# A mixture-of-experts front: two phases over sixteen batches turned into one loop of sixteen steps

**Trace summary.** The page is one execution under the profiler, slowest core; times in us unless marked ns, Lnnn a source line. Parts: engine busy times, 40 slices in busy tenths (PEclk is TensorE's granted clock), DMA queues, the critical chain, the costliest instruction groups (busy, mean ns, idle before and its releaser), DMA issues. The chain is left out here.

```text
span 1366.9 us, 37870 instructions
## 1 busy us (share of the span) xinstructions
PE 1256.7 (92%) x13002; PEld 1019.9 (75%) x13002; DVE 946.7 (69%) x3015; ACT 777.5 (57%) x2178; POOL 722.1 (53%) x813
## 2 busy tenths in 40 slices
PE   2999999997989997799999999999999997989996
PEld 1666666666976887687788878888887876976886
DVE  4888888885575457677777777777777764475456
ACT  1888888885435321566666666666666664435320
POOL 4555555543024210687777777777777763115210
PEclk9999999996799998899999999999999997799998
DMA  5000000000001302000000000000000000001202
GB/s 137 7 1 0 0 0 0 0 1 17 1 24 55 91 18 82 0 2 2 1 0 1 0 1 0 1 0 1 0 0 0 0 1 17 1 24 48 88 28 65
DMA packets 31654, 24.57 MB, mean 18 GB/s; under 512 B 3803, under 2 KB 29948, under 8 KB 31548
## 3 DMA queue, kind: packets, MB, share of 16 engines
q1 hardware_dynamic: 29020, 20.16, 5.1%
q10 hardware_dynamic: 2528, 3.15, 0.9%
HBM read 21.00 MB, written 2.29 MB: 17 GB/s over the span
## 5 line engine op out<-in xcount | busy, mean ns | idle before, releaser
L1473 ACT ACTIVATE b_prob<-b_S,b_shift 128x256 f32<-128x256 f32 x512 | 237.3, 481 | 197.7 <-DVE b_shift L1539 197.7
L1276 POOL TENSOR_TENSOR b_prob<-b_prob,b_r_sum 128x512 f32<-128x512 f32 x256 | 261.0, 1041 | 132.2 <-DVE b_r_sum L1546 131.9
L1539 DVE TENSOR_REDUCE b_shift<-b_S 128x2 f32<-128x512 f32 x256 | 158.8, 681 | 68.0 <-PE b_S L1353 67.8
L233 POOL TENSOR_TENSOR a_prob<-a_prob,a_shift 128x256 f32<-128x256 f32 (+1 forms) x128 | 103.3, 828 | 119.1 <-DVE a_shift L510 119.1
L1362 PE MATMUL b_K<-identity,b_prob 128*128 128x128 f32 x1024 | 133.7, 277 | 10.1 <-ACT b_v L1460 4.5
L1362 PEld LDWEIGHTS b_K<-identity,b_prob 128*128 128x128 f32 x1024 | 111.6, 141 | 24.4 <-issue 10.2
L1377 PE MATMUL b_K<-b_prob_t,b_v 128*64 128x256 f32 x1024 | 124.7, 385 | 1.7 <-DVE b_prob_t L1551 1.7
L315 PE MATMUL a_K<-identity,a_prob 128*128 128x128 f32 x768 | 116.2, 278 | 6.8 <-DVE a_o L528 6.8
L1473 ACT ACTIVATION_READ_ACCUMULATOR b_prob<-b_S,b_shift 128x1 f32 x512 | 108.4, 212 | 3.0 <-issue 3.0
L510 DVE CUSTOM_DVE_ANT_0 a_prob<-a_S,a_bias 128x256 f32<-128x256 f32 x256 | 107.5, 420 | 0.0
L1377 PEld LDWEIGHTS b_K<-b_prob_t,b_v 128*64 128x64 f32 x1024 | 68.4, 136 | 50.0 <-issue 20.6
(11 more groups left out here) (222 smaller groups left out, 3322.2 us busy)
## 6 DMA issues: line engine op xcount, KB each, us to landing
f_w_w_in<-wg SPq DMA_DIRECT2D x32, 128.0 KB, 2.2
f_w_w_in<-wu SPq DMA_DIRECT2D x32, 128.0 KB, 2.2
f_w_w_down<-wd SPq DMA_DIRECT2D x32, 128.0 KB, 2.1
out<-tokens SPq DMA_DIRECT2D x1, 2048.0 KB, 8.7
a_bias<-a_bias_by_distance SPq DMA_DIRECT2D x32, 32.0 KB
a_bias<-a_bias_by_distance ACTq DMA_DIRECT2D x32, 32.0 KB
b_w_in<-b_wqk SPq DMA_DIRECT2D x1, 768.0 KB, 5.1
b_w_in<-b_wv SPq DMA_DIRECT2D x1, 512.0 KB
```

The costliest lines, as they stand in the source:

```text
L233: last = nc.gpsimd.tensor_tensor(two, two, shift[:, GH * (g % 2):GH * (g % 2) + 2, t:t + 1].broadcast_to([128, 2, cols.stop - cols.start]) ...
L1276: nc.gpsimd.tensor_tensor(prob[at][:, :, :], prob[at][:, :, :], r, ALU.mult).then_inc(s["scaled"], 1)
L1473: last = nc.scalar.activation(prob[at][:, t, :], S[i][:, N * t:N * t + N], ACT.Exp, bias=shift[:, at, t:t + 1], accum_out=total[:, at, t:t ...
L1539: nc.vector.tensor_reduce(shift[:, at, :], S[i][:, :].rearrange("p (t k) -> p t k", t=NH), AX.X, ALU.max, negate=True).then_inc(s["mx"], 1)
```

**Old kernel.**

| | before |
|---|---|
| time, median of 3 runs | 1363.15 us (1361.47 to 1364.08) |
| the profiled execution: time / span | 1368.66 us / 1366.9 us |
| mean granted clock of TensorE | 0.953 |
| busy share of the span: PE, PEld, DVE, ACT, POOL | 92%, 75%, 69%, 57%, 53% |
| first front: first load issued, gather's first instruction | 321.82 us, 397.73 us |
| second front: gather's first instruction | 1220.38 us |

**Computes.**

```python
def _L0_ffn_ref(hidden_states, gate_w, Wg, Wu, Wd, Ws_g, Ws_u, Ws_d):
    cap = int(s * F_C / e)                                   # 32
    logits = jnp.einsum('bsd,ed->bse', hidden_states, gate_w)
    scores = jax.nn.softmax(logits, axis=-1).transpose(0, 2, 1)
    topk_w, topk_idx = jax.lax.top_k(scores, cap)
    ...                                                      # 16 experts on their own tokens
    gs = jnp.einsum('bsd,fd->bsf', hidden_states, Ws_g)
    us = jnp.einsum('bsd,fd->bsf', hidden_states, Ws_u)
    shared = jnp.einsum('bsf,df->bsd', jax.nn.gelu(gs, approximate=False) * us, Ws_d)
    return out + shared

x = x + attn_a(_layernorm(x)); x = x + ffn(_layernorm(x))
x = x + attn_b(_layernorm(x)); x = x + ffn(_layernorm(x))
```

**Modification.** The front becomes one loop of sixteen steps (and two more to drain it). At step t the loop does the shared expert of batch t and, until the eight pairs of batches are through, the turning and splitting of pair t+1; `arriving` and `complete` say which pair or which four batches belong to a step. GpSimd norms the odd pairs in two passes and ScalarE the even ones. Turned pairs share one bank `T`. Logits are made for four batches at a time, one batch in each group of 32 columns of the array, in fp32 with the gate as the resting operand, copied, and turned back with the identity. The shared expert's output is copied from one bank `Y` by ScalarE, pair by pair, and added to `x` by GpSimd; GpSimd also makes `of_expert`. The softmax sits at steps 8 and 9, and the search for the greatest, two pieces a step, in steps 10 to 15.

```diff
--- before.py
+++ after.py
@@ -644,12 +644,13 @@
 
     sb = lambda name, shape, dt=F32: ctx.enter_context(nc.sbuf_tensor(tag + name, shape, dt))
     bank = lambda name: ctx.enter_context(nc.psum_tensor(tag + name, [128, 512], F32))
-    C = 2 * F + E
+    LANE = 128 // BQ
+    C, SPLIT = 2 * F + LANE, 2 * F
     TWO, TILES = 2, 2 * NH
     PAIRS = NB // TWO
     ROUNDS = CAP // 8
...
+    SOFTMAX, WEIGH, SEARCH = 8, 9, 10
+    w_in, w_hi, w_lo = sb("w_in", [128, C]), sb("w_hi", [128, SPLIT], F32R), sb("w_lo", [128, SPLIT], F32R)
...
     hid = [sb(f"hid{u}", [128, FT, N]) for u in range(2)]
+    shared = [sb(f"shared{u}", [128, TILES, D]) for u in range(2)]
+    lt = sb("lt", [128, N])
...
+    of_pair = lambda p: slice(TILES * p, TILES * p + TILES)
+
+    def arriving(t):
+
+        return [p for p in (t + 1,) if p < PAIRS]
+
+    def complete(t):
+
+        return [q for q in range(NQ) if 2 * q + 1 in arriving(t - 1)]
 
...
     @blk.gpsimd
     def _(pool):
@@ -688,8 +700,9 @@
         nc.gpsimd.memset(consts[:, 2:3], -1.0).then_inc(s["ready"], 1)
         pool.wait_ge(s["ready"], 1)
         four = lambda c: consts[:, c:c + 1].broadcast_to([128, TILES])
-        for p in range(PAIRS):
-            tiles = slice(TILES * p, TILES * p + TILES)
+
+        def deviations(p):
+            tiles = of_pair(p)
             pool.wait_ge(s["mv"], p + 1)
...
+        def norm(p):
+            tiles = of_pair(p)
+            nc.gpsimd.tensor_tensor(xn_all[:, tiles, :], x[:, tiles, :], mv[:, tiles, 0:1].broadcast_to([128, TILES, D]),
+                                    ALU.subtract).then_inc(s["xc"], 1)
+            pool.wait_ge(s["xc"], p // 2 + 1)
+            nc.gpsimd.tensor_tensor(xn_all[:, tiles, :], xn_all[:, tiles, :],
+                                    rstd[:, 1, tiles].rearrange("p (t a) -> p t a", a=1).broadcast_to([128, TILES, D]),
+                                    ALU.mult).then_inc(s["xnp"], 1)
+
+        def add(p):
+            tiles = of_pair(p)
+            pool.wait_ge(s["yc"], p + 1)
+            nc.gpsimd.tensor_tensor(x[:, tiles, :], x[:, tiles, :], shared[p % 2][:, :, :], ALU.add).then_inc(s["xadd"], 1)
+
+        added = 0
+        for p in range(0, PAIRS, 2):
+            deviations(p)
+            deviations(p + 1)
+            norm(p + 1)
+            if p >= 4:
+                add(added)
+                added += 1
...
+        for p in range(added, PAIRS - 1):
+            add(p)
+        for g in range(NG):
+            pool.wait_ge(s["placed"], g + 1)
+            nc.gpsimd.tensor_tensor(of_expert[:, g, :, :],
+                                    token[:, g, :].rearrange("p (a c) -> p a c", a=1).broadcast_to([128, E, CAP]),
+                                    owns[:, :].rearrange("p (e a) -> p e a", a=1).broadcast_to([128, E, CAP]), ALU.mult)
+        add(PAIRS - 1)
 
     @blk.scalar
     def _(act):
-        def norm(b):
-            act.wait_ge(s["rstd"], b // TWO + 1)
...
+        def gelu(b):
             act.wait_ge(s["gg"], b + 1)
             need(act, s["hid"], b - 1)
             nc.scalar.activation(act_g[b % 2][:, :, :], G[b % 2][:, :].rearrange("p (t s) -> p t s", t=FT),
                                  ACT.Gelu).then_inc(s["gel"], 1)
-            if b == EXP_SLOT:
+
+        def copy_logits(q):
+            act.wait_ge(s["lgt"], q + 1)
+            need(act, s["lg"], q)
+            nc.scalar.copy(lt[:, :], LT[:, 0:N]).then_inc(s["ltc"], 1)
+
+        def copy_y(p):
+            act.wait_ge(s["y"], TWO * p + 2)
+            need(act, s["xadd"], p - 1)
+            nc.scalar.copy(shared[p % 2][:, :, :], Y[:, :].rearrange("p (t d) -> p t d", t=TILES)).then_inc(s["yc"], 1)
+
+        norm(0)
+        for p in arriving(0):
+            if p % 2 == 0:
+                norm(p)
+        act.wait_ge(s["w_loaded"], 64)
+        nc.scalar.copy(w_hi[:, :], w_in[:, 0:SPLIT]).then_inc(s["split"], 1)
+        high(0)
+        for t in range(NB + 2):
+            if t >= 3 and t % 2 == 1:
+                copy_y((t - 3) // 2)
+            if t < NB:
+                gelu(t)
+            for p in arriving(t):
+                high(p)
+            for p in arriving(t + 1):
+                if p % 2 == 0:
+                    norm(p)
+            for q in complete(t):
+                copy_logits(q)
+            if t == SOFTMAX:
                 act.wait_ge(s["low"], 1)
                 nc.scalar.activation(low[:, :, :], low[:, :, :], ACT.Exp).then_inc(s["exped"], 1)
+            if t == WEIGH:
+                act.wait_ge(s["turned"], 1)
+                nc.scalar.copy(left[0][:, :, :], T[:, :].rearrange("p (g n) -> p g n", g=NG)).then_inc(s["left0"], 1)
+        act.wait_ge(s["listed"], 1)
+        nc.scalar.copy(entry[:, :, :, :], L[:, 0:2 * NQ * E].rearrange("p (k q e) -> p k q e", k=2, q=NQ))
 
     @blk.vector
     def _(dve):
@@ -741,9 +813,11 @@
                 last = nc.vector.bn_aggr(mv[:, TILES * p + t, :], stat[:, p % 2, t, :])
             last.then_inc(s["mv"], 1)
 
-        def low_x(b):
-            dve.wait_ge(s["xth"], b + 1)
-            nc.vector.tensor_tensor(xt_lo[:, b, :], Y[b % 2][:, 0:N], xt_hi[:, b, :].bitcast(F32), ALU.subtract).then_inc(s["xtl"], 1)
+        def low_x(p):
+            dve.wait_ge(s["xth"], p + 1)
+            two = slice(TWO * p, TWO * p + TWO)
+            nc.vector.tensor_tensor(xt_lo[:, two, :], T[:, :].rearrange("p (b n) -> p b n", b=TWO), xt_hi[:, two, :].bitcast(F32),
+                                    ALU.subtract).then_inc(s["xtl"], 1)
 
...
-        def add(b):
-            dve.wait_ge(s["y"], b + 1)
-            tiles = slice(NH * b, NH * b + NH)
-            nc.vector.tensor_tensor(x[:, tiles, :], x[:, tiles, :], Y[b % 2][:, 0:N].rearrange("p (t d) -> p t d", t=NH),
-                                    ALU.add).then_inc(s["xadd"], 1)
-
...
+        def shifted():
...
+        for p in [0] + arriving(0) + arriving(1):
+            stats(p)
         dve.wait_ge(s["split"], 1)
-        nc.vector.tensor_tensor(w_lo[:, :], w_in[:, :], w_hi[:, :].bitcast(F32), ALU.subtract).then_inc(s["split"], 1)
-        for p in range(PAIRS):
-            if p + 2 < PAIRS:
-                stats(p + 2)
-            low_x(TWO * p)
-            low_x(TWO * p + 1)
-        for b in range(NB):
-            routing(b)
-            hidden(b)
-            if b > 0:
-                add(b - 1)
...
+        low_x(0)
+        for t in range(NB):
+            for p in arriving(t + 2):
+                stats(p)
+            if t == WEIGH:
+                weighted()
+            hidden(t)
+            for p in arriving(t):
+                low_x(p)
+            if t == SOFTMAX:
+                shifted()
+            if t >= SEARCH:
+                search(2 * (t - SEARCH))
+                search(2 * (t - SEARCH) + 1)
 
     @blk.tensor
     def _(pe):
-        def turn(b):
-            pe.wait_ge(s["xn"], b + 1)
-            need(pe, s["xtl"], b - 1)
+        def turn(p):
+            pe.wait_ge(s["xnp"] if p % 2 else s["xna"], p // 2 + 1)
+            need(pe, s["xtl"], p)
+            for t in range(TILES):
+                last = nc.tensor.transpose(T[:, 128 * t:128 * t + 128], xn_all[:, TILES * p + t, :], ident[:, :])
+            last.then_inc(s["xt"], 1)
+
+        def logit(q):
+            pe.wait_ge(s["xtl"], 2 * q + 2)
+            need(pe, s["ltc"], q)
+            for k, xt in enumerate((xt_hi, xt_lo)):
+                for j in range(BQ):
+                    last = nc.tensor.matmul(LT[LANE * j:LANE * j + LANE, 0:N], w_in[:, 2 * F:C], xt[:, BQ * q + j, :].bitcast(F32),
+                                            start=(k == 0), stop=(k == 1))
+            last.then_inc(s["lgt"], 1)
+
+        def turn_logits(q):
+            pe.wait_ge(s["ltc"], q + 1)
+            of_lane = ident[:, :].rearrange("p (j r) -> p j r", r=LANE)[:, :, 0:E]
             for half in range(NH):
-                last = nc.tensor.transpose(Y[b % 2][:, 128 * half:128 * half + 128], xn_all[:, NH * b + half, :], ident[:, :])
-            last.then_inc(s["xt"], 1)
-
-        def logit(b):
-            pe.wait_ge(s["xtl"], b + 1)
-            for half in range(NH):
-                at, rows, cols = E * (NH * b + half), slice(128 * half, 128 * half + 128), slice(2 * F, C)
-                nc.tensor.matmul(L[:, at:at + E], xt_hi[:, b, rows], w_hi[:, cols], start=True, stop=False)
-                nc.tensor.matmul(L[:, at:at + E], xt_lo[:, b, rows], w_hi[:, cols], start=False, stop=False)
-                last = nc.tensor.matmul(L[:, at:at + E], xt_hi[:, b, rows], w_lo[:, cols], start=False, stop=True)
+                at = BQ * E * (NH * q + half)
+                last = nc.tensor.matmul(L[:, at:at + BQ * E], lt[:, 128 * half:128 * half + 128], of_lane, start=True, stop=True)
             last.then_inc(s["lg"], 1)
 
...
         def down(b):
             pe.wait_ge(s["hid"], b + 1)
-            need(pe, s["xadd"], b - 1)
+            if b % TWO == 0:
```

(162 more changed lines are left out.)

**Estimate beforehand.** GpSimd was taken to limit the early steps: last pair near 351 us, nine steps of 2.3 us, 2 to 3 us wait, 4 us tail, end near 380 us. 17 us earlier, 34 over both passes: 1329 us, range 1312 to 1345.

**After the run.** The edit saved 1.5% of the run time.

| | before | after |
|---|---|---|
| time, median of 4 runs | 1363.02 us (1361.47 to 1364.08) | 1343.19 us (1341.27 to 1346.36) |
| ratio of times, 95% interval | | 0.9849 (0.9824 to 0.9875) |
| the profiled execution: time / span | 1368.66 / 1366.9 us | 1341.27 / 1339.1 us |
| mean granted clock | 0.953 | 0.977 |
| first front, first load to gather's first instruction | 321.82 to 397.73: 75.9 us | 322.19 to 386.58: 64.4 us |

The kernel is 19.8 us faster by the medians. The two fronts together are 151.9 - 128.8 = 23.1 us shorter. The ratio's interval is 17 to 24 us of 1363 us, so the fronts can account for the gain. (The two profiled executions differ by 27.8 us of span: the stretch between the fronts, which nothing changed, was 746.7 us in one and 741.6 us in the other.

The account below looks back on a forecast made before the run.

Parts of the forecast that it names:

- The first phase disappears: Front of the mixture stage: the change removes as a phase the turning of tokens and making of logits.
- the logits cost about 5 us a front: Logits as 32 wide matmuls in four column groups: under 1.5 us a quad, about 5 us in all.
- 28 to 30 records in 5 us: First phase before: by this count logits and transposes fill the 26 us before the first shared-expert matmul.
- The clock is up after a few microseconds: TensorE in the merged front: 43 us at full clock, plus about 3 us while the clock is still low.
- GpSimd limits the early steps: Early loop steps: GpSimd needs 6.2 to 7.5 us for two pairs; last pair near 351 us, TensorE alone at step 6.
- 2.15 us a batch for the shared expert: Second phase before: TensorE busy 5.00 of 5 us at clock 1.00, 20 records a batch, about 2.15 us each.
- the forecast's 34 us for the shared expert: Shared expert's part of TensorE's full-clock sum for a front, 34 + 9 = 43 us.
- Nine steps of 2.3 us: Loop steps following the last pair's arrival near 351 us, each 2.3 us.
- 2 to 3 us of softmax wait: Wait for the softmax in the front, added to the nine steps: 2 to 3 us.
- A tail of 4 us: End of the front, following the nine steps and softmax wait: 4 us, ending near 380 us.
- The way to the other side: Loop: GpSimd's and ScalarE's gaps hold TensorE's clock at 0.50, steps cost 5 us, near 1375 us; slower 0.05.

**Why the prediction was right in kind and too large.**

The main cause of the 19.8 us is that two halves work on TensorE together. The logits' new form takes work off TensorE, and the loop lets TensorE use the time and the clock that this frees. The new loop with the logits' old form took 1356.7 us, 0.45% under before; the old phases with the new form 1357.1 us, 0.36% under; both together 1.51%. So 0.70%, some 9.5 us, comes from neither alone; by the intervals of the three ratios I estimate 0.3 to 1.1%. The lengths of the two fronts say the same: the loop alone shortened them by 4.5 and 3.0 us, the new form alone by 2.8 and 2.7 us, both together by 11.5 and 11.6 us.

The traces show why. With the loop alone the narrow logits still fill TensorE (2.68 us for four batches in place of 1.37), and the granted clock falls to 0.50 behind five of the eight times that they are made. With the form alone the first phase stays at clock 0.50 up to 345 us, and TensorE and ScalarE wait for each other in it. With both, TensorE was busy without a gap from 340 to 360 us at clock 1.00. Two limits: the loop's half was tested as a whole, with its turning by pairs and GpSimd's norms and additions, and the form alone was tested with one placing of ScalarE's copy, so a part of the 0.70% may belong to that placing.

Point by point:

- *The first phase disappears, and the logits cost about 5 us a front.* Right: four times 1.00 + 0.37 us is 5.5 us; by the lengths of the steps, 4.52 us with four batches' logits and 2.77 us without, it is 7.0 us. (The forecast read 28 to 30 records in 5 us for the phase before; its rows show 26 and 27, on which nothing further rests.) Turning a pair costs 0.43 us where it follows straight on, 3.5 us for all, as forecast.
- *The clock is up after a few microseconds, and the gaps don't hold it down.* Right: the windows show 0.57 at 330 to 335 us and 1.00 behind it. The Trainium skill, TensorE: Matmul & The Clock Gate, What's actually happening, says that the clock follows how busy the engine has been. This case fits that only in part: in the loop with the old logits the clock fell behind most bursts of 24 narrow matmuls although the records have TensorE busy all the time.
- *GpSimd limits the early steps: the last pair arrives near 351 us, when TensorE alone would be at step 6, and nine steps follow.* The arrival was right, the limit was not. GpSimd had the last pair ready at 350.4 us, but TensorE, which limited these steps, began step 6 at 353.3 us, came to that pair at 354.8 us, and began the nine steps at 356.0 us. A step with logits and one without together took 7.3 us of TensorE's work, against 6.2 to 7.5 us that had been counted for GpSimd. The test that cut GpSimd's second pass from 1.12 to 0.28 us left the time at 1342.3 us, within its interval of the change. So the sum began its nine steps 5 us too early: 2.3 us because TensorE was later at step 6, and 2.8 us for step 6 itself, with its shared expert and its turning, which stands in no term of that sum.
- *2.15 us a batch for the shared expert.* Mis-sized. That was taken from records per window, 20 records a batch and 45 to 47 records in 5 us. The distance from one batch's first down matmul to the next is 2.29 us in the kernel before (372.28 to 374.57 us) and a plain step after takes 2.32 us. The count of a window includes those that only overlap it. Over sixteen steps that is 16 x 0.17 = 2.7 us a front, by which the forecast's 34 us for the shared expert were too low.
- *Nine steps of 2.3 us.* Mis-sized in one: step 7 still carries logits and took 3.97 us (356.02 to 359.99 us). The nine with the wait of the next point took 25.3 us, against 23.2 us in the sum.
- *2 to 3 us of softmax wait.* Right: step 9 took 5.03 us in place of 2.32, 2.7 us more, of which 1.8 us are two waits of TensorE and 0.42 us the turning of the weights. The waits come from VectorE's chain of maximum, subtraction, sum, reciprocal and weights: with a copy in place of the exponential, and so without two table loads of 1.28 us on ScalarE, TensorE's two waits of 1.07 and 0.74 us were the same. The chain began at 362.4 us, behind VectorE's product of step 8, some 2 us after the last logits had been turned back.
- *A tail of 4 us.* 5.3 us, from the end of step 15 (381.3 us) to 386.58: making `of_expert` takes 2.21 us on GpSimd, where it took 1.29 us on VectorE before, and the last addition follows it on the same engine.
- *The way to the other side: the clock stays at 0.50 in all the loop, every step costs 5 us, and the time ends near 1375 us.* It didn't come. Its sum is off as well: sixteen steps of 5 us from 330 us and a tail of 4 us end at 414 us, 16 us later than before in each front, which is near 1396 us.

Together the fronts became 11.5 us shorter each, not 17: the nine steps began 5 us late, took 2 us longer and were followed by a tail 1 us longer, less the 2 us by which the forecast had rounded its end up. At 1343.2 us the time stayed just inside the range, whose end of 1345 us is about half of the forecast gain: the clock, the logits and the wait were right, the engine that limits the early steps was not, and that the time still lay inside is owed to the width of the range. What stays open is whether a part is given back outside the fronts: 23.1 us of shorter fronts lie inside the interval of the time, but so does 19.8, and the unchanged stretch between the fronts varies by 7 us from one profiled execution to another. Moving `of_expert` back to VectorE, and the softmax to other steps, were not tried.

**What to carry to other kernels.**

Before a loop is merged, add up each engine's work step by step, by start-to-start distances and not by records in a window; when two engines come out within a microsecond of each other, neither should be called the limit. A merged loop pays where it puts wide matmuls early and keeps TensorE full, and here it paid in full only with the narrow matmuls gone. Try the two halves of such a change separately: here each was measured at less than half a per cent, and both together at one and a half.

**What the runs showed of the hardware.**

- Narrow matmuls can keep TensorE busy in the records and yet be followed by a fall of its clock: in the loop with the old logits the clock was 1.00 at 340 to 345 us and 0.75 in the next window, busy 5.00 of 5 us, and 0.66 to 0.71 in three windows of the second front (1148 to 1153 us among them). It fell behind five of eight bursts. Where the logits were wide and in column groups, it stayed at 1.00 through the same steps. Narrowness isn't all there is to it: in the two phases with the wide logits, where TensorE was busy for 3.91 to 4.55 of 5 us, the clock was 0.50 from 335 to 345 us.
- The same two waits of TensorE inside one step, 1.07 and 0.74 us, were followed by a clock of 1.00 in both fronts of the profiled change, and by 0.66 for a window in one front each of the two kernels that are the change but for GpSimd's short pass and but for the copy in place of the exponential; those fronts were 1.2 to 1.4 us longer.
- A GpSimd operation on 128x512 took 1.04 us with one broadcast operand and 1.28 us with two full ones in this loop. VectorE's low part of the shared expert's weights took 0.98 to 0.99 us beside such an operation in all four kernels with the loop, with 512 or 528 columns, and 0.69 to 0.71 us in the two with the old phases, where GpSimd was at an operation on 128x4. GpSimd's pass that began in that time took 1.37 us in the change and 1.04 us later. That the one slows the other was not tested.
